# Keys ahead of queries, the second weight behind the last stacks, the first stacks in halves, and parts in two buffers

**Profile.** The page is one execution under the profiler, slowest core; times in us unless marked ns, Lnnn a source line. Parts: engine busy times, 40 slices in busy tenths (PEclk is TensorE's granted clock), DMA queues, the critical chain, the costliest instruction groups (busy, mean ns, idle before and its releaser), DMA issues.

```text
span 785.0 us, 15259 instructions
## 1 busy us (share of the span) xinstructions
PE 728.8 (93%) x4796; PEld 536.4 (68%) x4796; DVE 498.6 (64%) x1037; ACT 453.1 (58%) x751; POOL 355.8 (45%) x581
## 2 busy tenths in 40 slices
PE   4798999999998789999999999999799999999997
PEld 2477788888876356666666666665467888888885
DVE  2168999989889557767777767667415445434432
ACT  0336555555554267777777777776555565555553
POOL 1025655556564556666666666656442211222200
PEclk9999999999999989999999999999999999999999
DMA  8731324423310777676676676778800000000001
GB/s 241 240 90 43 116 83 125 119 80 115 116 32 14 139 135 155 153 153 151 150 151 154 147 155 149 152 142 199 122 14 1 28 14 14 27 28 28 14 27 41
DMA packets 83370, 79.67 MB, mean 101 GB/s; under 512 B 22958, under 2 KB 71982, under 8 KB 83326
## 3 DMA queue, kind: packets, MB, share of 16 engines
q1 hardware_dynamic: 81710, 78.92, 42.4%
q10 hardware_dynamic: 1616, 0.19, 0.2%
HBM read 57.13 MB, written 21.66 MB: 100 GB/s over the span
## 4 chain that ended last, share of the span: by engine, by line
PE 62%; issue 8%; DVE 8%; DMA 6%; POOL 5%; ACT 4%; SPq 2%; POOLq 0%; ACTq 0%; DVEq 0%
PE ps L1770 11%; PE ps L1784 11%; PE ps L1489 7%; PE ps L1462 4%; PE ps L1480 4%; PE ps L1509 4%; PE ps L1644 3%; PE ps L1572 3%; PE ps L1520 3%; PE ps L1630 3%; DVE squares L1264 2%; ACT probsT L969 2%; DMA k_stack<-parts_dram 2%; DMA parts_dram<-part_pairs 2%; SPq L667 2%
## 5 line engine op out<-in xcount | busy, mean ns | idle before, releaser
L969 ACT ACTIVATE probsT<-ps 128x1024 f32<-128x1024 f32 x128 | 131.0, 1024 | 54.5 <-PE ps L1630 54.4
L1384 DVE TENSOR_TENSOR hidden_low<-hidden,hidden_high 128x512 fp32r<-128x512 f32 x64 | 46.1, 720 | 107.0 <-ACT hidden_high L1073 59.1
L1070 ACT ACTIVATE hidden<-ps,b_fc 128x512 f32<-128x512 f32 x64 | 44.1, 689 | 73.5 <-PE ps L1770 72.5
L733 POOL TENSOR_TENSOR scores<-scores,row_max 128x640 f32<-128x640 f32 x32 | 42.2, 1318 | 72.6 <-DVE row_max L1109 72.6
L1630 PEld LDWEIGHTS ps<-q_stack,k_stack 49*128 49x128 f32 x512 | 39.1, 189 | 51.5 <-issue 31.5
L1644 PE MATMUL ps<-probsT,v_ones 128*32 128x256 f32 x1024 | 69.8, 393 | 4.5 <-ACT probsT L969 4.4
L1630 PE MATMUL ps<-q_stack,k_stack 49*128 49x256 f32 x512 | 65.7, 335 | 6.9 <-DMA k_stack<-parts_dram 4.0
L1274 DVE TENSOR_REDUCE neg_max<-ps 128x4 bf16<-128x344 f32 x128 | 59.4, 505 | 7.8 <-PE ps L1599 7.2
L1489 PE MATMUL ps<-x_res,w_q 128*128 (+1 forms) x256 | 63.7, 393 | 0.0
L1489 PEld LDWEIGHTS ps<-x_res,w_q 128*128 128x128 f32 x256 | 47.3, 194 | 11.1 <-issue 5.5
L894 ACT ACTIVATE weightT<-ps 80x1024 f32<-80x1024 f32 x32 | 32.6, 1018 | 37.7 <-PE ps L1509 37.6
(11 more groups left out here) (191 smaller groups left out, 1827.5 us busy)
## 6 DMA issues: line engine op xcount, KB each, us to landing
parts_dram<-part_pairs SPq DMA_DIRECT2D x64, 256.0 KB
q_stack<-parts_dram SPq DMA_DIRECT2D x96, 128.0 KB, 5.4
k_stack<-parts_dram SPq DMA_DIRECT2D x96, 128.0 KB, 6.0
adj<-in_adj SPq DMA_DIRECT2D x16, 440.0 KB, 3.6
xT<-in_xT SPq DMA_DIRECT2D x16, 256.0 KB, 2.6
x_res<-in_x SPq DMA_DIRECT2D x16, 256.0 KB, 3.5
x_in<-in_x SPq DMA_DIRECT2D x16, 256.0 KB, 2.6
gate_rows<-rows_dram SPq DMA_DIRECT2D x16, 256.0 KB, 7.2
```

What stands on the lines that cost most here:

```text
L733: nc.gpsimd.tensor_tensor(scores[:, par, d], scores[:, par, d], row_max[:, d].unsqueeze(3).broadcast_to([P, T, H, M]), ALU.subtract).then_ ...
L969: nc.scalar.activation(probsT[:, s % 4, :], ps[:, COLS:COLS + 2, :].rearrange("p a n -> p (a n)"), ACT.Exp).then_inc(exp_made, 1)
L1070: nc.scalar.activation(hidden[:, s % RAW, :], ps[:, FC1[s % FC1_BANKS], :], ACT.Gelu, bias=b_fc1[:, m:m + 1]).then_inc(gelu_made, 1)
L1384: nc.vector.tensor_tensor(hidden_parts[1][:, s % H_SLOTS, :], hidden[:, s % RAW, :], hidden_parts[0][:, s % H_SLOTS, :], ALU.subtract).the ...
```

**Starting point.**

- median of 3 runs: 787.52 us (785.19 to 788.74)
- profiled execution: 786.66 us, span 785.0 us
- mean granted clock of TensorE: 0.984
- PE busy: 728.8 us (93%)
- VectorE (DVE) busy: 498.6 us (64%)
- ScalarE (ACT) busy: 453.1 us (58%)
- GpSimd (POOL) busy: 355.8 us (45%)
- chain that ended last: PE 62%; issue 8%; DVE 8%; DMA 6%; POOL 5%; ACT 4%

**Computes.**

```python
x1 = _ln(x) * (scale1 + 1.0) + shift1
qkv = (x1 @ mat_qkv_w.T + qkv_bias).reshape(B, L, 3, H, hd)
q, k, v = [jnp.transpose(qkv[:, :, i], (0, 2, 1, 3)) for i in range(3)]
q = _l2norm(q) * sm
k = _l2norm(k)
scores = jnp.einsum('bhqd,bhkd->bhqk', q, k)
probs = jax.nn.softmax(scores, axis=-1)
o = jnp.einsum('bhqk,bhkd->bhqd', probs, v)
...
x = x + attn_out * gamma1
x2 = _ln(x) * (scale2 + 1.0) + shift2
h = jax.nn.gelu(x2 @ fc1_w.T + fc1_b, approximate=False)
x = x + (h @ fc2_w.T + fc2_b) * gamma2
```

**Modification.** It has four parts. The scaling of queries and keys becomes two multiplies, keys (w = 1) first, and transposes, copies, subtractions and stores follow in that order. The first stacks (batch 0) are fetched as heads 0 to 3 and then 4 to 7 of each half, with the row of maxima between, and the first scores wait for the first four alone. The load of `w_fc2` is issued one turn later, behind the fetches of the last batch. The parts are stored in two tensors in turn, and the store of batch 1 waits for the first half of batch 0's fetches alone.

```diff
-    parts_dram = nc.dram_tensor("parts_dram", (2, HT, 2, HD, C2 * N), F32, kind="Internal").ap()
+    parts_dram = [nc.dram_tensor(f"parts_dram_{n}", (2, HT, 2, HD, C2 * N), F32, kind="Internal").ap() for n in ("even", "odd")]
...
+    ORDER = (1, 0)
...
         def put_high(n, par):
-            for w in range(2):
-                sp.wait_ge(high_made, 2 * n + w + 1)
-                sp.dma_start(parts_dram[w, :, 0], parts[:, par, w, 0].bitcast(F32)).then_inc(parts_out, 16)
+            for i, w in enumerate(ORDER):
+                sp.wait_ge(high_made, 2 * n + i + 1)
+                sp.dma_start(parts_dram[par][w, :, 0], parts[:, par, w, 0].bitcast(F32)).then_inc(parts_out, 16)
...
-        def fetch(stack, par, slot, w, part):
+        def fetch(stack, par, slot, w, part, heads=slice(0, HT), made=stack_in):
             for c in range(C2):
                 at = HALF * c + slot * SLOT
-                sp.dma_start(stack[at:at + SLOT, par].bitcast(F32), parts_dram[w, :, part, :, c * N:(c + 1) * N].rearrange("h d n -> d h n")
-                             ).then_inc(stack_in, 16)
+                sp.dma_start(stack[at:at + SLOT, par, heads].bitcast(F32), parts_dram[par][w, heads, part, :, c * N:(c + 1) * N].rearrange("h d n -> d h n")
+                             ).then_inc(made, 16)
...
         def turn(f, b, c, d, par):
-            if b is not None:
+            if isinstance(b, int) and b == 0:
+
+                first, others = slice(0, HT // 2), slice(HT // 2, HT)
+                get_high(0, 1 - par, first, first_heads_in)
+                get_low(0, 1 - par, first, first_heads_in)
+                max_row(0, 1 - par)
+                get_high(0, 1 - par, others)
+                get_low(0, 1 - par, others)
+                sp.wait_ge(first_heads_in, FETCHED)
+            elif b is not None:
+                if isinstance(b, int) and b == 1:
+                    sp.wait_ge(stack_in, FETCHED)
                 get_high(b, 1 - par)
                 get_low(b, 1 - par)
                 max_row(b, 1 - par)
-            if isinstance(f, int) and f == B - 1:
+            if isinstance(b, int) and b == B - 1:
                 sp.wait_ge(qk_mm, T * B)
                 sp.dma_start(w_fc2[:], t["w_fc2T"].rearrange("(k p) n -> p k n", p=P)).then_inc(fc2_in, 16)
             if f is not None:
-                ge(sp, stack_in, f * FETCHED)
+                if not (isinstance(f, int) and f == 1):
+                    ge(sp, stack_in, f * FETCHED)
...
-            for w in range(2):
-                act.wait_ge(qkt_mm, 2 * f + w + 1)
+            for i, w in enumerate(ORDER):
+                act.wait_ge(qkt_mm, 2 * f + i + 1)
                 nc.scalar.activation(parts[:, par, w, 0, :], ps[:, QK_BANK + 1 - w, :], ACT.Copy).then_inc(high_made, 1)
...
         def unit_qk(f):
-            dve.wait_ge(root_step, 13 * (f + 1))
             ge(dve, qkt_mm, 2 * f)
-            nc.vector.tensor_tensor(qkn[:].rearrange("p t (h d) -> p (t h) d", d=HD), qk[:].rearrange("p t (h d) -> p (t h) d", d=HD),
-                                    root[0][:].unsqueeze(2).broadcast_to([P, HH, HD]), ALU.mult).then_inc(qkn_made, 1)
+            by = root[0][:].rearrange("p (t w h) -> p t w h", t=T, w=2)
+            for i, w in enumerate(ORDER):
+                dve.wait_ge(root_step, 13 * f + 12 + i)
+                nc.vector.tensor_tensor(qkn[:, :, w * F:(w + 1) * F].rearrange("p t (h d) -> p t h d", d=HD),
+                                        qk[:, :, w * F:(w + 1) * F].rearrange("p t (h d) -> p t h d", d=HD),
+                                        by[:, :, w, :].unsqueeze(3).broadcast_to([P, T, H, HD]), ALU.mult).then_inc(qkn_made, 1)
...
         def split_qk(f, d):
-            pe.wait_ge(qkn_made, f + 1)
...
-            for w in range(2):
+            for i, w in enumerate(ORDER):
+                pe.wait_ge(qkn_made, 2 * f + i + 1)
                 for tt in range(T):
...
         def col_scores(c, par, s):
             if s == 0:
-                pe.wait_ge(stack_in, FETCHED * (c + 1))
+                if isinstance(c, int) and c == 0:
+                    pe.wait_ge(first_heads_in, FETCHED)
+                else:
+                    pe.wait_ge(stack_in, FETCHED * (c + 1))
                 pe.wait_ge(m_row_in, 32 * (c + 1))
+            if isinstance(c, int) and c == 0 and s == HT // 2:
+                pe.wait_ge(stack_in, FETCHED)
```

More of the change, by code:

```diff
@@ L536, in stages @@
      root_step, qkn_made, qkt_mm, high_made, rest_made, short_made, parts_out, low_out, stack_in, s_mm, max_made, m_mm, m_out,
-     m_row_in, st_mm, exp_made, pv_mm, os_out, otok_mm, den_made, otok_made, ot_mm, ot_out, proj_mm, gated_made,
+     m_row_in, first_heads_in, st_mm, exp_made, pv_mm, os_out, otok_mm, den_made, otok_made, ot_mm, ot_out, proj_mm, gated_made,
      biased, rows_mm, rows_out, rows_stored, rows_in, res_made, ones_set, key_ones_in, gated_bias, seeded, pairs_made, blocks_made) = sems(
@@ L540, in stages @@
         "v_out", "sq_made", "ss_made", "root_step", "qkn_made", "qkt_mm", "high_made", "rest_made", "short_made",
-        "parts_out", "low_out", "stack_in", "s_mm", "max_made_a", "m_mm", "m_out", "m_row_in", "st_mm", "exp_made_a",
+        "parts_out", "low_out", "stack_in", "s_mm", "max_made_a", "m_mm", "m_out", "m_row_in", "first_heads_in", "st_mm", "exp_made_a",
         "pv_mm_a", "os_out", "otok_mm", "den_made", "otok_made", "ot_mm", "ot_out", "proj_mm", "gated_made", "biased", "rows_mm", "rows_out", "rows_stored", "rows_in",
@@ L654, in put_high, with get_high @@
         def put_high(n, par):
-            for w in range(2):
-                sp.wait_ge(high_made, 2 * n + w + 1)
-                sp.dma_start(parts_dram[w, :, 0], parts[:, par, w, 0].bitcast(F32)).then_inc(parts_out, 16)
+            for i, w in enumerate(ORDER):
+                sp.wait_ge(high_made, 2 * n + i + 1)
+                sp.dma_start(parts_dram[par][w, :, 0], parts[:, par, w, 0].bitcast(F32)).then_inc(parts_out, 16)
         def put_low(n, par):
-            for w in range(2):
-                sp.wait_ge(rest_made, 2 * n + w + 1)
-                sp.dma_start(parts_dram[w, :, 1], parts[:, par, w, 1].bitcast(F32)).then_inc(low_out, 16)
-        def fetch(stack, par, slot, w, part):
+            for i, w in enumerate(ORDER):
+                sp.wait_ge(rest_made, 2 * n + i + 1)
+                sp.dma_start(parts_dram[par][w, :, 1], parts[:, par, w, 1].bitcast(F32)).then_inc(low_out, 16)
+        def fetch(stack, par, slot, w, part, heads=slice(0, HT), made=stack_in):
             for c in range(C2):
                 at = HALF * c + slot * SLOT
-                sp.dma_start(stack[at:at + SLOT, par].bitcast(F32), parts_dram[w, :, part, :, c * N:(c + 1) * N].rearrange("h d n -> d h n")
-                             ).then_inc(stack_in, 16)
-        def get_high(n, par):
+                sp.dma_start(stack[at:at + SLOT, par, heads].bitcast(F32), parts_dram[par][w, heads, part, :, c * N:(c + 1) * N].rearrange("h d n -> d h n")
+                             ).then_inc(made, 16)
+        def get_high(n, par, heads=slice(0, HT), made=stack_in):
             sp.wait_ge(parts_out, 2 * 16 * (n + 1))
@@ L674, in get_high, with get_low @@
                 if Q_PARTS[slot] == 0:
-                    fetch(q_stack, par, slot, 0, 0)
+                    fetch(q_stack, par, slot, 0, 0, heads, made)
                 if K_PARTS[slot] == 0:
-                    fetch(k_stack, par, slot, 1, 0)
-        def get_low(n, par):
+                    fetch(k_stack, par, slot, 1, 0, heads, made)
+        def get_low(n, par, heads=slice(0, HT), made=stack_in):
             sp.wait_ge(low_out, 2 * 16 * (n + 1))
-            fetch(q_stack, par, Q_PARTS.index(1), 0, 1)
-            fetch(k_stack, par, K_PARTS.index(1), 1, 1)
+            fetch(q_stack, par, Q_PARTS.index(1), 0, 1, heads, made)
+            fetch(k_stack, par, K_PARTS.index(1), 1, 1, heads, made)
         def get_rows(d):
@@ L777, in roots @@
             pool.wait_ge(seeded, 4 * (f + 1))
-            ge(pool, qkn_made, f)
+            ge(pool, qkn_made, 2 * f)
             for n in range(3):
@@ L1219, in take_qk @@
             if isinstance(f, int):
-                ge(dve, qkn_made, f)
+                ge(dve, qkn_made, 2 * f)
             nc.vector.tensor_tensor(qk[:, tt, :], ps[:, qk_bank(f, tt), :], bias_qk[:], ALU.add).then_inc(qk_out, 1)
@@ L1277, in rests @@
         def rests(f, par):
-            for w in range(2):
-                dve.wait_ge(high_made, 2 * f + w + 1)
+            for i, w in enumerate(ORDER):
+                dve.wait_ge(high_made, 2 * f + i + 1)
                 ge(dve, low_out, 2 * 16 * (f - 1))
```

**Forecast.** The prediction took the attention phase as bound by nearly always busy TensorE, trading work with ScalarE each turn. 5.6 + 0.7 + 4.0 + 2.0 = 12.3 us less than 787.5 us, stated as 775.5 us, range 771 to 784 us.

**Effect.** New time over old: 0.985, so faster.

The changed kernel takes 776.94 us (median of 4 runs, 774.76 to 777.59), the kernel before 788.13 us (785.19 to 789.53). The recorded ratio is 0.985, with a 95% interval of 0.9817 to 0.9882 (the two medians by themselves give 0.986). The profiled execution of the changed kernel took 774.76 us, the fastest of its four, so what is read from it is some 2 us more favourable than the median. The profiled execution of the kernel before took 786.66 us, 1.5 us under its median.

What follows compares the result with a forecast made beforehand.

Steps and rivals of the forecast that it cites:

- 5.6 from the steady turns: Attention turns: keys scaled first remove TensorE's 0.72 us wait, but ScalarE's order limits the gain to 0.4 us, over 14 turns.
- 0.7 at the first scores: Start of attention: last wait only 0.55 us, eight warming matmuls stay; 0.7 us counted, with the earlier transposes.
- 6.0 at the last stacks: End of attention: with the weight behind the stacks, TensorE's wait goes, 4.0 us, plus 2 us from matmuls no longer slow.
- the slow matmuls: Behind the wait for the last stacks: four matmuls take 0.80 against 0.50 us as the clock fell; 2 us estimated gain.
- two buffers for nothing: Storing of parts: two buffers in turn lift a DMA queue wait that nobody on the path waits for, 0 us.
- The feared way: Attention: half multiplies cost more under GpSimd contention, earlier-landing weight holds GpSimd's split until second feed-forward waits; 790 us, no separate chance.

**Why the time came out as predicted, and which terms were off.**

The forecast was 775.5 us, within 771 to 784; the measured 776.94 us lies inside. Its sum took 12.3 us from the time before: 5.6 from the steady turns, 0.7 at the first scores, 6.0 at the last stacks. (787.5 less 12.3 is 775.2, not the 775.5 that it states.) The profiled spans differ by 11.9 us, the medians by 11.2 us. What follows is by the profiled executions: 5.6 us at the last stacks, 3.5 us in the steady turns, 2.8 us at the start.

**The main cause: the last stacks, the copies of queries and keys from which the last batch's scores are computed, no longer queue behind the weight. Right.** The 1 MB load of the second feed-forward weight used to be issued ahead of the stores and fetches of the last batch; TensorE then stood 3.98 us and ran its next scores in 0.80 instead of 0.50 us. The forecast gave 4.0 us for the wait and 2 us for the slow matmuls. With this move alone the stretch between the gates' multiplies of batches 13 and 14 fell from 25.61 to 20.05 us and the kernel ran at 0.9935 of the time before; with the move undone and the rest kept it took 27.14 us and the kernel 0.9932. So it is worth 5.6 us by itself, half of the gain, and 7.1 us once the turns are shorter (27.14 against 20.00 us). TensorE's granted clock in that region, before (two windows) and after (the third; windows of the trace: stretch, length, busy time and count of PE, PEld, DVE, ACT and POOL, granted clock, DMA share, GB/s):

```profile
556.00:572.00 16.00, 11.53 (x81) 7.12 (x79) 4.47 (x10) 7.76 (x12) 1.76 (x2) 0.81 0.63 76
566.00:568.00 2.00, 1.71 (x6) 1.03 (x6) 0.00 (x0) 0.87 (x1) 1.27 (x1) 0.50 0.00 0
```

```profile
556.00:572.00 16.00, 14.67 (x116) 9.00 (x116) 3.81 (x8) 9.60 (x13) 8.66 (x9) 1.00 0.18 66
```

Before, the granted clock was 0.50 (1.2 GHz) in 566 to 568 us, right behind the 3.98 us without matmuls; after, it stays at 1.00 (2.4 GHz). The Trainium skill, page TensorE: Matmul & The Clock Gate, section HAM oscillation, describes DMA waits that bring the clock to half rate in this way; the trace agrees.

**Scaling and transposing the keys ahead of the queries shortens every steady turn by 0.4 us, 5.6 us in all. Right for one turn of two, too large in all.** The turns gave 3.13 us over twelve and 0.33 us in the next, 3.5 us. The step that failed: one turn, in which VectorE's multiply took 2.35 us and TensorE waited 0.72 us, was taken for all. In every second turn from batch 5 on the same multiply took 1.22 us and TensorE did not wait for it. The list of waits had it: TensorE waited for this multiply 10 times, 9.6 us in all, over 16 batches. The time between ScalarE's last two exponentials of a turn shows it:

| | turn with the slow multiply | turn with the fast one |
|---|---|---|
| before | 2.41 (365.93 to 368.34) | 1.86 (346.87 to 348.73) |
| after | 1.90 (343.33 to 345.23) | 1.87 (362.40 to 364.27) |

So 0.5 us went in one turn of two, and nothing in the other: two turns fell from 38.7 to 38.17 us (38.55 us where one of them took 19.51 us). The multiply's length is decided by contention. In the turn that the forecast read, GpSimd's addition of the gate rows starts 0.01 us ahead of it:

```profile
364.18 1.28 POOL L810 TENSOR_TENSOR x_res<-x_res,gate_rows 128x512 f32 x1
364.19 2.35 DVE L1264 TENSOR_TENSOR squares<-qk,root 128x1024 f32<-128x1024 f32 x1 [1.93 <-POOL root L782]
```

The two start within 0.1 us of each other in all steady turns, and whichever starts first runs in its own time (multiply 1.22 us, addition 1.27 us) while the other takes 2.3 us. With that addition moved behind GpSimd's next task in the old kernel, the multiply took 1.22 or 1.23 us in all steady turns but the last, TensorE waited for it in none of those, and twelve turns took 229.47 us against 232.07 before and 228.94 after. The Trainium skill, page SBUF — State Buffer, section Who interferes with whom, says: "Issue order, not op shape, decides who blocks." The trace agrees.

After the change the two halves of the multiply take 2.45 to 2.59 us together with the waits in them, in every turn; splitting shortened nothing on VectorE. It gains because TensorE transposes the keys meanwhile and waits 0.19 us for the queries. With a single multiply and the rest of the change kept, the addition came first by 0.04 to 0.08 us in the turns, and twelve took 235.63 us, more than before.

**0.7 us at the first scores. Too small in the profiled run, elsewhere within the spread.** The profiled run gained 2.84 us up to the first batch's multiply by the gates. Most of this goes with the clock: the windows of 266 to 268 us, before and after:

```profile
266.00:268.00 2.00, 2.00 (x5) 0.97 (x4) 1.69 (x4) 0.84 (x2) 0.95 (x3) 0.50 1.16 144
```

```profile
266.00:268.00 2.00, 2.00 (x6) 0.80 (x6) 1.35 (x3) 0.19 (x1) 1.73 (x5) 1.00 0.50 146
```

The eight warming matmuls took 3.60 us in place of 5.04 us. The changed kernel with only the weight moved back, the same instructions in this stretch and nearly the same idle time ahead of the transposes before them (0.58 and 0.95 us against 0.65 and 0.96 us), was granted 0.50 there and took 4.74 us for them. From VectorE's multiply of queries and keys of batch 1 to that of batch 3 it needed 42.77 us, against 43.41 us before and 40.64 us in the profiled run after. So the change gave 0.64 us where the clock fell all the same, which is hardly clear of the spread: the old kernel with only the weight moved, whose instructions there are those of the kernel before, needed 43.18 us, and the old kernel with only GpSimd's addition moved 42.74 us. Of the 2.13 us between 42.77 and 40.64 us, 1.55 us lie ahead of the first scores (8.08 against 6.53 us from the multiply of batch 1), where the clock differed. The other 0.57 us are a wait for the second batch's stacks, which SyncE's queue brought later; whether that hangs on the clock too is not shown. The other three runs of the changed kernel fit this: their mean granted clock was 0.986 and they took 776.48 to 777.59 us, the profiled one had 0.990 and took 774.76 us.

So the sum hit partly by luck, by two errors that cancel in the profiled run: 2.1 us too much in the turns (5.6 for 3.5), 2.1 us too little at the start (0.7 for 2.8). Without the clock's part, 5.6, 3.5 and 0.6 us make 9.7 us, which is what lies between the profiled execution before (786.66 us) and the median after. The other 1.5 us between the medians are that much by which the kernel before usually ran longer than in its profiled execution; no trace shows where.

**The first stacks in halves within the 0.7 us, two buffers for nothing. Not contradicted, and not shown.** With the first stacks fetched whole, TensorE waited 1.51 us for them, and yet the kernel ran at 0.9845 of the time before, beside 0.985 for the whole change; the intervals, 0.3% to each side, would hide 2 us. Between this trace and that of the changed kernel with the weight moved back, the 1.6 us that the halves gained at the first scores were down to 0.2 us by the second batch, whose parts were stored no sooner as the queue was busy with the twelve extra transfers of the halves. The two buffers were not tried by themselves. The two single changes, keys ahead (0.9934) and the weight (0.9935), multiply to 0.987, so they carry all of the gain but what the intervals hide.

**The feared way, half multiplies that cost more and GpSimd held up by the later weight, cost nothing.** The halves do take longer on VectorE than the one multiply (2.45 to 2.59 us against 1.22 or 2.35), but TensorE does not wait for them as long. The weight landed 5.3 us after its issue at 553.38 us. GpSimd waited 9.14 us for the gate rows (9.98 us before the change). Its split of the weight starts at 561.87 us, released by VectorE, and the rest of the span took 202.05 us against 202.04 us:

```profile
561.87 0.61 POOL L861 CAST w_high<-w_fc 128x512 fp32r<-128x512 f32 x1 [1.26 <-DVE x_low_even L1396]
```

**What to carry to other kernels.**

Look at the last turn of a pipeline for bulk loads that share its queue: one load issued behind the last urgent fetches, without any change to the work, gave half of this gain. Moving it gave more once the turns were shorter, so the two changes are best measured apart and together. Before a wait seen in one turn is multiplied by the number of turns, look at the neighbouring turns and at how often the list of waits has it. Where VectorE and GpSimd start such operations with two operands at nearly the same moment, moving the one that nobody waits for may give as much as splitting the other.

**What the runs showed of the hardware that was not expected.**

Two parities of the same loop settle on different winners of one contention, by 0.04 us or less, and keep them: from batch 5 to batch 14 the same multiply took 1.22 and 2.35 us in turn (in the two steady turns ahead of these it took 2.28 us both times). And a stretch with the same instructions and idle times equal within 0.1 us was granted TensorE's full clock in one profiled execution (3.60 us for eight matmuls) and half of it in another (4.74 us), so that a single profiled run says little on gains of 1 or 2 us that hang on the clock.
